# First norms of graphs 4 to 7 kept in the input buffer, the last two graphs computed whole, a new order

**Profiler page.** One profiled execution on the slowest core, in us unless ns is written; L12 is line 12 of the kernel. 1 busy time (PEld: TensorE's weight loads), 2 busy tenths in 40 slices (PEclk: granted clock), 3 DMA queues, 4 the chain that ended last, 5 costly groups with the idle time before them and its releaser, 6 DMA issues.

```text
span 199.1 us, 5163 instructions; the slowest of 8 cores (196.5 to 199.1 us)
## 1 busy us (share of the span) xinstructions
PE 184.5 (93%) x1764; PEld 142.3 (71%) x1764; DVE 149.5 (75%) x530; ACT 120.9 (61%) x367; POOL 109.3 (55%) x156
## 2 busy tenths in 40 slices
PE   5989999899999999999999999999999499599990
...
DVE  1365488633558899889986777797998969996963
ACT  4356368665448143377985999632824578977830
POOL 3049336415639965957214893798695206653631
PEclk9999999999999999999999999999999979969999
...
## 3 DMA queue, kind: packets, MB, share of 16 engines
...
## 4 chain that ended last, share of the span: by engine, by line
PE 79%; DVE 9%; issue 3%; DMA 3%; ACT 2%; POOL 1%; SPq 1%; POOLq 0%; DVEq 0%; ACTq 0%
PE psum L452 62%; PE psum L602 5%; PE psum L550 5%; DMA probs<-weights_dram 3%; DVE scores_or_probsT L905 3%; PE psum L460 2%; PE psum L616 2%; PE psum L591 2%; DVE x L870 1%; DVE minus_min L915 1%; POOL actT_lo L1032 1%; PE psum L515 1%; ACT qkT L655 1%; PE psum L499 1%; ACT input_or_hT L703 1%
## 5 line engine op out<-in xcount | busy, mean ns | idle before, releaser
L452 PE MATMUL psum<-actT_hi,w_sides_hi 128*128 128x256 f16 x144 | 39.4, 274 | 1.7 <-POOL actT_lo L1032 0.8
L452 PE MATMUL psum<-actT_lo,w_sides_hi 128*128 128x256 f16 x144 | 39.4, 274 | 0.0
L452 PE MATMUL psum<-actT_hi,w_sides_lo 128*128 128x256 f16 x144 | 39.4, 273 | 0.0
L723 ACT ACTIVATE probs<-scores_or_probsT,minus_max 128x128 f32<-128x128 f32 x96 | 37.1, 392 | 1.4 <-DVE minus_max L905 1.4
L1070 POOL TENSOR_TENSOR probs<-probs,prob_scale 128x512 f32<-128x512 f32 x24 | 25.0, 1054 | 23.0 <-DVE prob_scale L938 23.0
L655 ACT ACTIVATE sidesT_hi<-psum 128x512 f16<-128x512 f32 x24 | 14.3, 594 | 22.3 <-PE psum L452 22.2
L779 DVE TENSOR_TENSOR sidesT_lo<-psum,sidesT_hi 128x512 f16<-128x512 f32 x24 | 16.5, 687 | 11.8 <-ACT sidesT_hi L655 11.8
L905 DVE CUSTOM_DVE_ANT_0 scores_or_probsT<-psum,edge_bias 128x128 f32<-128x128 f32 x96 | 21.4, 284 | 3.4 <-PE psum L591 3.4
L452 PE MATMUL psum<-x1T_hi,w_sides_hi 128*128 128x256 f16 x72 | 20.2, 281 | 1.5 <-DVE x1T_lo L779 1.5
L452 PE MATMUL psum<-x1T_hi,w_sides_lo 128*128 128x256 f16 x72 | 20.4, 283 | 0.0
L452 PE MATMUL psum<-x1T_lo,w_sides_hi 128*128 128x256 f16 x72 | 20.3, 282 | 0.0
...
## 6 DMA issues: line engine op xcount, KB each, us to landing
...
```

What stands on the lines that cost most here:

```text
L452: last = pe.matmul(to, lhs(lh, t), rhs(rh, t), start=(t == 0 and k == 0), stop=(t == HC - 1 and k == 2))
L723: last = act.activation(probs[s][:, h, :], scores_or_probsT[s][:, h, :], ACT.Exp, bias=minus_max[s][:, h:h + 1], scale=-1.0, accum_out=row ...
```

**Timings so far.**

| what | value |
|---|---|
| time, median of 3 runs | 201.66 us |
| the profiled execution | 201.16 us, span 199.1 us on core 0 |
| PE busy | 184.5 us, 93% |
| VectorE (DVE) busy | 149.5 us, 75% |
| ScalarE (ACT) busy | 120.9 us, 61% |
| GpSimd (POOL) busy | 109.3 us, 55% |
| chain of waits, PE's share | 79% (DVE 9%, issue 3%, DMA 3%) |

**Computes.**

```python
def gnn(h, adj):                         # two layers
    adj_tri = triu(adj, k=1);  diag = triu(adj, k=0) - adj_tri
    for l in range(2):
        m_left, m_right = h @ W_left[l].T, h @ W_right[l].T
        u_left, u_right = h @ m_left.T / sqrt(H), h @ m_right.T / sqrt(H)
        u = u_left * adj_tri + u_left * diag + u_right * adj_tri.T
        e = exp(u) * adj
        att = e / (sum(e, axis=2) + 1e-10)
        ctx = att @ (h @ W_lin[l].T + b_lin[l])
        h = relu((ctx - mean) / (std(ctx, ddof=1) + 1e-3) * ln_a[l] + ln_b[l])
    return h

def attention(x, adj):                   # 12 heads of 32
    q, k, v = x @ Wq.T, x @ Wk.T, x @ Wv.T + bv
    a = einsum("bnhd,bmhd->bhnm", q, k) * H ** -0.5 + adj
    a = softmax(where(all(a == 0, -1), -inf, a));  a = nan_to_num(a)
    return einsum("bhnm,bmhd->bnhd", a, v) @ Wo.T + bo

x = layernorm(x + gnn(x, adj))           # the first norm: x1
x = layernorm(x + attention(x, adj))     # the last norm: the result
```

**Modification.** Three things are changed together. For graphs 4 to 7 the first norm, the residual and the result lie in `input_or_hT` of their set instead of `x1`, and the wait for the store of graph n-4 is gone. LATE is empty, so graphs 6 and 7 go through the whole-graph steps as the others do. The table of steps is replaced by another; in it the last steps of graphs 0 to 3 stand much later, among those of graphs 4 to 7, and new waits guard the buffers that graph n then shares with graph n-4 (v, oT, x1T, scores_or_probsT). The pieces of the table below show where the steps `x1` to `store` stand in both; the start of the table is changed too.

```diff
-4:m_lo0_1 4:load_adj 4:m_hi0_2 7:load_adj 5:load_x 0:bn_sum 4:m_lo0_2 3:ctx1 0:aggr_sum 1:root_sum 7:x_lo 0:var_sum 1:x1
-0:w_lo10 4:u0 6:x_lo 4:masks 5:u0 6:m0_0 2:bn_ctx1 4:mask0 3:bn_ctx1 0:root_sum 5:lin_bias0 2:aggr_ctx1 0:x1 6:m_hi0_0
...
-7:ctx1 7:bn_ctx1 2:oT 4:root_sum 4:x1 5:root_sum 2:o_hi 3:oT 1:store 7:aggr_ctx1 7:root_ctx1 5:x1 2:o_lo 4:xT 3:o_hi
-7:spread1 4:xT_hi 7:scale1 7:shift_ctx1 5:xT 3:o_lo 2:y 3:y 5:xT_hi 5:xT_lo 7:norm1 6:gain 4:xT_lo 2:add 2:bn_out 6:sum
-7:gain 4:qk0 3:add 2:aggr_out 3:bn_out 2:var_out 3:aggr_out 3:var_out 2:root_out 6:bn_sum 2:result 7:sum 3:root_out
-4:qk1 3:result 4:qk_hi0 6:aggr_sum 4:edge_bias 4:qk_lo0 4:qk_hi1 4:qk2 7:bn_sum 6:var_sum 7:aggr_sum 4:qk_lo1 2:store
-4:qk_hi2 3:store 7:var_sum 6:root_sum 6:x1 4:qk_lo2 6:xT 6:edge_bias 4:direct 7:root_sum 7:x1 6:xT_hi 6:xT_lo 4:scores0
-7:xT 7:xT_hi 7:xT_lo 4:scores1 4:scores2 4:min 4:probs0 4:probs1 4:probs2 6:qk0 5:direct 5:scores0 4:live 4:inverse
...
-6:root_out 7:y 6:result_y 7:bn_y 7:aggr_out 6:store 7:var_out 7:root_out 7:result_y 7:store
...
+0:residual 1:p_scale2 7:u1 2:probs2 3:scores0 1:v_bias 6:u1 5:var_sum 4:root_sum 2:inverse 5:root_sum 4:edge_bias 0:pT0
+7:mask1 0:p_copy0 7:side1 0:v 6:mask1 3:scores1 7:lin1 4:x1 2:prob_scale 5:x1 7:exp1 3:probs0 5:xT 4:xT 6:side1 0:v_bias
...
+5:direct 0:oT 0:o_hi 6:bn_sum 1:y 3:v 6:aggr_sum 5:scores0 3:inverse 2:p_scale2 6:var_sum 5:scores1 7:edge_bias
+6:root_sum 5:probs0 6:x1 5:scores2 5:probs1 1:add 3:prob_scale 6:xT 7:xT 1:bn_out 3:v_bias 3:p_scale0 0:o_lo 4:direct
+7:xT_hi 7:xT_lo 2:pT2 4:scores0 4:scores1 6:xT_hi 6:xT_lo 5:probs2 0:y 3:residual 5:v 2:p_copy2 3:p_scale1 4:scores2
+3:pT0 5:inverse 4:min 5:min 4:probs0 3:p_copy0 4:probs1 3:pT1 4:probs2 4:inverse 3:p_scale2 6:qk0 6:qk_hi0 4:live
+4:prob_scale 3:pT2 6:qk1 1:aggr_out 6:qk_hi1 4:p_scale0 0:add 5:v_bias 4:p_scale1 6:qk2 6:qk_lo0 6:qk_hi2 0:bn_out 2:oT
...
+2:bn_out 7:v 2:aggr_out 7:probs1 6:pT0 0:var_out 6:p_scale2 2:var_out 4:o_lo 3:add 5:p_scale2 7:min 6:pT1 5:pT1 6:pT2
+7:probs2 4:y 7:live 7:inverse 6:p_copy0 6:p_copy1 7:prob_scale 6:v_bias 1:result 0:root_out 6:p_copy2 3:bn_out
+7:p_scale0 5:p_copy0 4:add 5:pT2 5:p_copy1 6:oT 7:pT0 3:aggr_out 7:p_scale1 7:pT1 5:p_copy2 7:v_bias 0:result 5:oT
...
+3:root_out 3:result 2:root_out 6:y 2:result 4:root_out 7:oT 5:o_lo 6:add 5:y 4:result 7:o_hi 6:bn_out 7:o_lo 3:store
+6:aggr_out 6:var_out 7:y 2:store 5:add 5:bn_out 6:root_out 6:result 5:aggr_out 7:add 5:var_out 7:bn_out 4:store 0:store
+7:aggr_out 6:store 7:var_out 5:root_out 7:root_out 5:result 7:result 5:store 7:store
 """
...
-LATE = (6, 7)
+LATE = ()
...
+        def x1_of(n):
+
+            return x1[n][:, :] if n < SETS else input_or_hT[n % SETS][:, :, :].rearrange("p c s -> p (c s)")
...
+        def last_o(n):
+            return f"oT{THIRDS - 1}" if n in LATE else "oT"
...
-                sp.dma_start(out[n], x1[n % SETS][:, :]).then_inc(result_stored[n % SETS], 16)
+                sp.dma_start(out[n], x1_of(n)).then_inc(result_stored[n % SETS], 16)
...
-                transpose_rows(n, "xT", x1[n % SETS])
+                transpose_rows(n, "xT", x1_of(n))
...
+            def xT_hi(n):
+                if n >= SETS:
+
+                    act.wait_ge(filled.sem, filled.latest((first(n) - SETS, QK_STEPS[-1]), (n - SETS, "v")))
+                copied(n, "xT", x1T[HI][pair_set(n)][:, :, n % PAIR, :], chunks(n, "xT"))
+
+            def o_hi(n):
+                if n >= SETS:
+
+                    act.wait_ge(filled.sem, filled.at(n - SETS, "y"))
+                copied(n, "oT", oT[HI][n % SETS][:, :, :], chunks(n, "oT"))
...
+            def value_bias(n):
+                if n >= SETS:
+
+                    dve.wait_ge(filled.sem, filled.at(n - SETS, last_o(n - SETS)))
+                biased(n, "v", v[n % SETS][:, :], BV)
...
-                return dve.tensor_scalar(x1[s][:, :], source, moments[k][s][:, 0:1], ln_scale[k][s][:, :],
+                return dve.tensor_scalar(x1_of(n), source, moments[k][s][:, 0:1], ln_scale[k][s][:, :],
                                          ALU.subtract, ALU.mult)
 
             def first_norm(n):
-                if n >= SETS:
-
-                    dve.wait_ge(result_stored[n % SETS], loads(n - SETS))
                 normed(n, FIRST, "sum", z[n % SETS][:, :]).then_inc(x1_ready.sem, 1)
 
             def last_norm(n):
-                normed(n, LAST, "out", x1[n % SETS][:, :]).then_inc(result_ready.sem, 1)
+                normed(n, LAST, "out", x1_of(n)).then_inc(result_ready.sem, 1)
...
                 dve.wait_ge(bias_ready.sem, bias_ready.at(n, "edge_bias"))
                 stage_free(dve, n)
+                if n >= SETS:
+
+                    dve.wait_ge(filled.sem, filled.at(n - SETS, last_o(n - SETS)))
                 dve.wait_ge(filled.sem, filled.at(n, FILLS["direct"][-1]))
...
-                dve.scalar_tensor_tensor(out=x1[s][:, :], in0=bank(n, "y", 0, H), scalar=1.0 / W_SCALE,
-                                         in1=x1[s][:, :], op0=ALU.mult, op1=ALU.add).then_inc(dve_took.sem, 1)
+                dve.scalar_tensor_tensor(out=x1_of(n), in0=bank(n, "y", 0, H), scalar=1.0 / W_SCALE,
+                                         in1=x1_of(n), op0=ALU.mult, op1=ALU.add).then_inc(dve_took.sem, 1)
...
-                pool.tensor_tensor(x1[s][:, :], x1[s][:, :], row[:, BO, :], ALU.add).then_inc(residual_ready.sem, 1)
+                pool.tensor_tensor(x1_of(n), x1_of(n), row[:, BO, :], ALU.add).then_inc(residual_ready.sem, 1)
```

More of the change, by code:

```diff
@@ L85 @@
-3:p_copy0 3:v_bias 6:root_ctx1 7:edge_bias 3:p_copy1 6:spread1 3:p_copy2 6:scale1 5:var_sum 6:shift_ctx1 7:att1 6:norm1
-7:ctx1 7:bn_ctx1 2:oT 4:root_sum 4:x1 5:root_sum 2:o_hi 3:oT 1:store 7:aggr_ctx1 7:root_ctx1 5:x1 2:o_lo 4:xT 3:o_hi
-7:spread1 4:xT_hi 7:scale1 7:shift_ctx1 5:xT 3:o_lo 2:y 3:y 5:xT_hi 5:xT_lo 7:norm1 6:gain 4:xT_lo 2:add 2:bn_out 6:sum
-7:gain 4:qk0 3:add 2:aggr_out 3:bn_out 2:var_out 3:aggr_out 3:var_out 2:root_out 6:bn_sum 2:result 7:sum 3:root_out
-4:qk1 3:result 4:qk_hi0 6:aggr_sum 4:edge_bias 4:qk_lo0 4:qk_hi1 4:qk2 7:bn_sum 6:var_sum 7:aggr_sum 4:qk_lo1 2:store
@@ L90 @@
-4:qk_hi2 3:store 7:var_sum 6:root_sum 6:x1 4:qk_lo2 6:xT 6:edge_bias 4:direct 7:root_sum 7:x1 6:xT_hi 6:xT_lo 4:scores0
-7:xT 7:xT_hi 7:xT_lo 4:scores1 4:scores2 4:min 4:probs0 4:probs1 4:probs2 6:qk0 5:direct 5:scores0 4:live 4:inverse
-6:qk_hi0 5:probs0 6:qk1 6:qk_hi1 4:residual 5:scores1 5:scores2 6:residual 6:qk2 6:qk_lo0 4:prob_scale 6:qk_hi2
-4:p_scale0 4:v 4:p_scale1 6:qk_lo1 4:pT0 5:probs1 6:qk_lo2 6:direct 5:probs2 4:pT1 5:min 6:scores0 5:live 5:inverse
-5:prob_scale 6:min0 6:scores1 4:p_scale2 6:live0 5:p_scale0 5:v 4:p_copy0 4:pT2 4:p_copy1 5:v_bias 5:p_scale1 6:scores2
@@ L95 @@
-6:probs0 5:pT0 7:direct 5:pT1 4:p_copy2 5:p_scale2 6:min1 6:inverse0 6:min2 5:p_copy0 6:probs1 4:v_bias 5:pT2 6:v
-7:scores0 5:residual 5:p_copy1 6:probs2 6:live1 4:oT 7:min0 6:inverse1 7:residual 6:prob_scale0 7:v 7:scores1 5:p_copy2
-4:o_hi 6:live2 5:oT 6:prob_scale1 7:scores2 4:o_lo 7:min2 7:probs0 6:inverse2 6:p_scale0 7:live0 6:prob_scale2 5:o_hi
-7:inverse0 6:pT0 5:o_lo 7:probs1 6:p_scale1 7:min1 6:p_scale2 7:probs2 7:prob_scale0 4:y 7:v_bias 7:live1 7:inverse1
-7:prob_scale1 6:v_bias 6:p_copy0 7:p_scale0 6:pT1 5:y 4:add 6:pT2 7:live2 7:inverse2 7:p_scale1 7:pT0 6:p_copy1 7:pT1
@@ L100 @@
-7:prob_scale2 7:p_scale2 6:p_copy2 6:oT0 4:bn_out 6:o_hi0 6:oT1 5:add 6:oT2 6:o_hi1 7:p_copy0 4:aggr_out 5:bn_out 7:pT2
-6:o_hi2 6:o_lo1 7:p_copy1 4:var_out 7:p_copy2 6:o_lo0 6:o_lo2 5:aggr_out 6:y 7:oT0 5:var_out 4:root_out 7:oT2 7:oT1
-7:o_hi0 4:result 6:bn_y 5:root_out 7:o_lo0 5:result 7:o_hi1 7:o_hi2 5:store 4:store 6:aggr_out 7:o_lo1 6:var_out 7:o_lo2
-6:root_out 7:y 6:result_y 7:bn_y 7:aggr_out 6:store 7:var_out 7:root_out 7:result_y 7:store
+0:load_w0 1:load_xT 1:x_hi 0:load_xT 0:w_hi0 0:load_w1 0:x_hi 3:load_xT 1:first_x_lo 2:load_xT 0:load_w2 0:load_w3
@@ new lines @@
+0:load_w4 3:load_adj 0:w_lo0 0:first_x_lo 0:w_hi1 0:w_lo1 3:x_hi 0:m0_0 2:x_hi 3:x_lo 0:w_hi2 2:load_adj 0:w_lo2
+0:load_adj 0:m_hi0_0 0:w_hi3 0:w_lo3 1:load_adj 2:x_lo 2:m0_0 2:m0_1 1:masks 0:load_lin0_rows 0:m0_1 0:load_w8 0:w_hi4
+0:m_hi0_1 0:load_w6 0:w_lo4 0:m_lo0_0 0:m_lo0_1 2:m_hi0_0 0:m0_2 0:m_hi0_2 0:m_lo0_2 2:m_lo0_0 0:w_hi8 0:edge_bias
+1:lin0 1:u0 2:m_hi0_1 2:m0_2 0:load_w7 1:mask0 0:masks 0:load_w5 0:u0 3:masks 1:side0 1:exp0 0:w_lo8 1:lin_bias0
+2:m_hi0_2 1:att0 1:ctx0 2:m_lo0_1 0:mask0 1:bn_ctx0 1:aggr_ctx0 2:m_lo0_2 0:side0 2:masks 3:edge_bias 0:exp0 1:root_ctx0
@@ new lines @@
+0:w_hi6 1:spread0 0:lin0 0:lin_bias0 2:u0 3:u0 1:scale0 2:mask0 0:load_rows 0:w_hi7 1:shift_ctx0 1:norm0 3:mask0 0:att0
+0:w_hi5 3:side0 0:load_w12 0:ctx0 0:load_w9 1:zT 0:bn_ctx0 3:lin0 0:aggr_ctx0 1:relu 0:root_ctx0 0:spread0 2:side0
+0:load_w10 0:scale0 3:exp0 0:shift_ctx0 2:exp0 0:norm0 2:att0 3:att0 2:lin0 0:zT 0:w_lo5 3:lin_bias0 1:h_hi 0:relu
+0:h_hi 0:load_w11 2:lin_bias0 0:w_lo7 3:ctx0 2:ctx0 0:load_w13 0:w_hi11 1:h_lo 2:bn_ctx0 3:bn_ctx0 0:w_hi9 2:aggr_ctx0
```

(41 more changed lines are left out.)

16 lines of the change are left out of this document (9 added, 7 removed).

**After the run.** Change in run time: -3.8%.

| | before | after |
|---|---|---|
| time, median | 201.82 us | 193.62 us |
| ratio (95% interval) | 1 | 0.962 (0.955 to 0.969) |
| span on core 0 | 199.1 us | 191.1 us |
| median span of an undisturbed core, all executions | 198.5 us | 191.0 us |

The change makes the kernel 3.8% faster, 8.2 us.

What follows compares the result with a forecast made beforehand. The prediction took PE to bound most of the kernel, with VectorE what PE waits for in stretches from 150 to 180 us. Its terms, 2.6 + 1.3 + 1.6 - 2.0 = 3.5 us gained, gave 198.2 us, range 194.5 to 202.0.

Steps and rivals of the forecast that it cites:

- the holes from 150 to 180 us: PE idles 5.3 us there, waiting for VectorE; late work of graphs 0 to 3 can fill most; half counted, 2.6 us.
- Without holes the clock stays up: PE's granted clock, 0.83 to 0.93 from 150 to 180 us, stays up without gaps: 2.6 us within reach, 1.3 counted.
- One product with ident_scaled less for graphs 6 and 7: Without thirds, graphs 6 and 7 each lose one float32 product of 0.81 us on PE; 1.6 us counted as gain.
- The tail pays 2 us: At the kernel's end, whole copies, the returning add and a coarser chain of min, scale and copy cost 2 us.
- The start counts nothing: The start of the table of steps is reordered too; no gain or loss was counted for it.
- both halvings: Because VectorE was nearly full from 150 to 180 us, half the idle time and clock gains counted: 2.6 and 1.3 us.
- The rival, VectorE piled up and 204 us: Deferred work of graphs 0 to 3 makes VectorE bound the last 60 us: 204 us; chance of slower 0.08.

**Why the prediction was right in its direction and wrong in its size.**

The prediction was 198.2 us (194.5 to 202.0), a gain of 3.5 us; measured were 193.6 us, a gain of 8.2 us.

The measured cause is the order of the later 529 of the 832 steps. With the kernel after, but its first 303 steps back in the old order, the median span of an undisturbed core (from its first to its last instruction) was 191.5 us, where it is 191.0 with the whole new order and 198.5 in the kernel before. With the kernel before, but the first 303 steps in the new order, the time stayed (ratio 1.007, interval 0.995 to 1.020), and so it did with the new home of the first norms alone (ratio 0.999, interval 0.993 to 1.006): the wait for the store, which the prediction named as the reason of the holes, cost nothing that can be seen as a wait. The whole forms of graphs 6 and 7 (all heads at once instead of by thirds) are worth 0.8 us of the median span. The new home is what permits the order: the first norm of graph 4 now comes at 129 us, ahead of the results of graphs 0 to 3 (176 to 182 us), and with the old buffer it would have to wait for one of them.

**PE bounds the kernel, and the holes from 150 to 180 us are what can be won.** Right. PE's idle time there went from 5.3 us to 0.35; about 0.9 us of new holes came between 120 and 140 us. The prediction counted half of the 5.3 us, 2.6. This was the first step that failed: "The work for VectorE isn't less, though, and it was nearly full there; I count half of each". VectorE was still nearly full (28.2 of 30 us) and PE still didn't wait. Its share of this stretch was taken for a bound, and it was none: in the kernel before VectorE was 27.1 us busy on core 0 and 29.05 on core 7, with the same 5.3 us of holes in PE. Those holes were waits for single steps of VectorE (2.0 us for a reading of scores, 1.5 for the halves of x1T, 1.3 for those of q and k) by the step that stood next in PE's list. Nor was its work the same: on core 0 it is 1.5 us less in all, and 2.8 us more of it is done from 8 to 150 us, where VectorE had been idle for 34 of 142 us; behind 150 us 35.7 us of it are left where there were 39.7.

**Without holes the clock stays up.** Right, and halved for the same reason. The granted clock was 0.83 to 0.93 in these stretches and is now 1.00. A core without the loss had shown 2.6 us; the prediction counted 1.3. That core (7), which had nothing to win from the clock, went from 196.5 to 190.9 us; core 0 went from 199.1 to 191.1, 2.4 us more. The windows from 154 to 158 and from 158 to 162 us of core 0 before show the loss:

```profile
154.00:158.00 4.00, 1.29 (x40) 0.85 (x39) 3.90 (x15) 1.75 (x7) 1.77 (x2) 1.00 0.00 0
158.00:162.00 4.00, 3.87 (x34) 2.65 (x38) 3.20 (x15) 4.00 (x22) 0.00 (x0) 0.57 0.02 6
```

PE was idle 2.7 of the first 4 us, and in the next 4 the mean granted clock was 0.57, so that most of them passed at the lower of the two levels, 2.4 and 1.2 GHz. The Trainium skill, "TensorE: Matmul & The Clock Gate", Part 1, has the half rate as the default that activity releases. By that rule filled holes bring the clock back, and the trace after agrees, with 1.00 from 150 to 180 us.

**One product with ident_scaled less for graphs 6 and 7, 1.6 us.** The 1.7 us of PE are gone. With the thirds put back in the places of the whole steps the median core took 0.8 us more, since the thirds give back a part in a shorter tail. The two terms belong together.

**The tail pays 2 us.** It paid 0.7: from the last matmul to the end 5.4 us instead of 4.65. This was the second step that failed, "I put this at 2 us". The whole high and low halves of the last graph (0.49 and 0.56 us) run behind y of another graph, and PE has no hole there that waits for the coarser softmax; the add of 0.52 us is the new link.

**The start counts nothing.** Right within what can be seen: the new early part alone gives nothing, and putting the old one back costs 0.5 us of the median span.

On core 0 the terms are -4.9 + 0.9 (holes), -2.4 (clock), -1.7 (products) and +0.7 (tail), together -7.4 us of the 8.0; 0.6 us are assigned to nothing. With both halvings undone and the tail at 0.7 the prediction's own sum would have been 5.3 + 2.6 + 1.6 - 0.7 = 8.8 us, beside the measured 8.2; it leaves out the 0.9 us of new holes.

**The rival, VectorE piled up and 204 us,** came in no run by its own mechanism. Worse orders did take longer, but by waits and not by a full VectorE. With the attention of graphs 4 to 7 moved 25 or 60 places back in the table the kernel took 208 and 214 us with the same instructions, and VectorE was only 21.9 and 18.9 of the 30 us from 150 to 180 busy; behind all other work it took 220 us. With the thirds of graphs 6 and 7 back and their low halves right behind their high halves, among other new places, VectorE waited 4.6 us for ScalarE, and the median span of an undisturbed core was 200.1 us.

What stays open is which moves inside the later part make the gain. That deferred steps of graphs 0 to 3 fill PE's holes is shown for single holes and not for the time: with only y, add, norms and stores of graphs 2 and 3 deferred in the old order, holes of 1.3 and 1.5 us shrank to nothing and to 0.4 us, but one of 1.8 us opened where these products had been, the norms of 4 and 5 came no sooner, and the time didn't move (ratio 1.003). Nor do the runs separate the earlier start from the better fit of neighbouring steps.

Why a step in a bad place costs more than itself can be read with the Trainium skill, "PSUM — Partial Sum Buffer", section "Engine vs sequencer instructions": "ScalarE/VectorE/GpSimdE queues are strict FIFO." The trace with the badly placed thirds agrees: VectorE stood still for 4.6 us in six waits in front of low halves of oT, with steps of other graphs behind them in its list.
